# Two weights turned by VectorE in place of TensorE in a gated graph network (one core)

## The chip, the core and the metric

The kernel runs on one core of a Trainium2 chip. TensorE multiplies matrices into PSUM, VectorE and ScalarE do elementwise work, GpSimd small work, SyncE issues DMAs; 16 DMA engines carry them. The metric is the time of the whole program on the device in microseconds, the median of several runs.

## The reference

x is (16, 512, 256), adj (512, 512), all in float32. Three steps, then a residual with a layer norm:

```python
h = x
for _ in range(3):
    a = einsum('nm,bmd->bnd', adj, h)          # a_in and a_out are the same here
    av = concatenate([a, a], axis=-1)
    z = sigmoid(av @ w3.T + w3_b + h @ u3.T + u3_b)
    r = sigmoid(av @ w4.T + w4_b + h @ u3.T + u3_b)
    hv = tanh(av @ w5.T + w5_b + (r * h) @ u5.T + u5_b)
    h = (1 - z) * h + z * hv
out = layernorm(x + h)                         # over the last axis, eps 1e-5
```

w3, w4 and w5 are (256, 512), u3 and u5 (256, 256). Because both halves of av are the same, the kernel works with the sum of a weight's two column halves, (256, 256).

## The kernel before

**Tiling.** Two batch items, the slots s = 0 and 1, make a pair; 8 pairs. Each pair runs six units k (three steps of two slots, s = k % 2). The state of a slot is held transposed, hT (feature on the partitions, two halves j of 128x512), and in rows, nat. All products are made of split operands: a high part (`_hi`, a cast to fp32r by ScalarE) and a low part (`_lo`, the rest, subtracted by VectorE), three matmuls each (lines 442 to 444).

**TensorE's order in a unit:** u3 with the state (`old_state`), w4 and w3 with a, w5 with a, u5 with r h, then the adjacency product of the next unit (24 matmuls; the others have 12 each). All engines run their programs strictly in the order of the code, and wait for each other by semaphores.

**Start.** SyncE loads adj, x of the first slot, u3, w4, w3, w5, u5, and x of the second slot (line 331 in rows, line 332 as `x_mixed`, another order of the rows). A weight comes with its 256 rows in two blocks of 128 on the partitions; VectorE adds its column halves (`add_weight_halves`, line 844), TensorE turns it with four transposes of 128x128 against an identity (`prepare`, line 536, in the order of `PREP`), ScalarE casts it out of PSUM (`prepare_high`, 668), VectorE subtracts (`prepare_low`, 827). All five weights go that way.

**The second slot's start.** Its hT isn't made on TensorE. VectorE turns x_mixed in blocks of 32 by 32 (`transpose_x(0, 1)`, line 876, ahead of unit 0), SyncE moves the blocks with four DMAs into hT[1] (`move_x`, 309), ScalarE casts hT[1] (`x_state_hi`, 648) and VectorE subtracts (`state_low`, 815). Its rows are cast by `new_rows(p, 1)` (line 743), which is ScalarE's first work of every pair, and subtracted by `new_rows_low`, after which the adjacency product of unit 1 can begin. In unit 0 ScalarE's program reads: rows of the second slot, sigmoid for r, cast of r h, sigmoid for z, `x_state_hi` (line 765), tanh (`candidate`, 699), casts of a for unit 1 (`a_high`, 660). VectorE's `update` (line 880) follows the tanh: difference, gate and sum for both halves, then low part of a, turned blocks, low part of a, turned blocks.

Of the kernel before, what the change touches and what calls it, by code (L numbers as in the profile page):

```python
# [52 lines left out]
def gated_graph_steps_kernel(nc: bass.Bass, x, adj, w3_w, w3_b, u3_w, u3_b, w4_w, w4_b,  # L53
# [6 lines left out]
    P = 128  # L60
# [17 lines left out]
    def half(p, k, j):  # L78
        return 2 * UNITS * p + (2 * k + j + 1)
# [21 lines left out]
    with ctx:  # L101
        def sb(name, shape, dt=F32):
            return ctx.enter_context(nc.sbuf_tensor(name, shape, dt))

        def sem(name):
            return ctx.enter_context(nc.semaphore(name))
# [7 lines left out]
        def pair_of(name, shape, dt):  # L114
# [32 lines left out]
        nat = pair_of("nat", [P, NT * D], F32)  # L147
        hT = pair_of("hT", [P, DT, N], F32)
        y = pair_of("y", [P, NT, D], F32)
        w5_sum = sb("w5_sum", [P, DT, D])  # L150
        r_sb = sb("r_sb", [P, DT, N])
        z_sb = sb("z_sb", [P, DT, N])
        v_sb = sb("v_sb", [P, DT, N])
# [7 lines left out]


        adj_in = sb("adj_in", [P, NT, N])
        w_in = {"w3": v_sb, "w4": r_sb, "w5": z_sb,
                "u3": change[:, 0, :].rearrange("p (t d) -> p t d", t=DT),
                "u5": change[:, 1, :].rearrange("p (t d) -> p t d", t=DT)}
        w_sum = {"w4": rh[:, 0, :].rearrange("p (t d) -> p t d", t=DT),
                 "w3": rh[:, 1, :].rearrange("p (t d) -> p t d", t=DT),
                 "w5": w5_sum[:, :, :]}
        w_nat = {**w_sum, "u3": w_in["u3"], "u5": w_in["u5"]}  # L170

        banks = [ctx.enter_context(nc.psum_tensor(f"bank{i}", [P, N], F32)) for i in range(8)]

# [4 lines left out]
        chunk_bank = [v_bank, a_bank]  # L178
        tile_bank = row_bank + gate_bank
        PREP = [("adj", 0, 4), ("adj", 1, 5), ("adj", 2, 6), ("adj", 3, 7),  # L180
                ("u3", 0, 4), ("w4", 0, 6), ("w3", 0, 7), ("w5", 0, 0), ("u5", 0, 1)]
        SPLIT = {what: q + 1 for q, (what, i, bank) in enumerate(PREP)}


# [20 lines left out]

        warm_ready = sem("warm_ready")
        prep_hi = sem("prep_hi")
        r_ready = sem("r_ready")
        z_ready = sem("z_ready")
        v_ready = sem("v_ready")  # L210
# [90 lines left out]
        def _(sp):  # L301
# [24 lines left out]
            for tiles, loaded in ((slice(0, NT // HALVES), first_rows_loaded), (slice(NT // HALVES, NT), x_loaded[0])):  # L326
                sp.dma_start(x_in[0][:, tiles, :], x_rows[0][:, tiles, :]).then_inc(loaded, 16)
            sp.dma_start(adj_in[:, :, columns:N], adj_rows[:, :, columns:N]).then_inc(adj_loaded[1], 16)
            for w, src in (("u3", u3_w), ("w4", w4_w), ("w3", w3_w), ("w5", w5_w), ("u5", u5_w)):
                sp.dma_start(w_in[w][:, :, :], src.rearrange("(t p) i -> p t i", p=P)).then_inc(w_loaded[w], 16)  # L330
            sp.dma_start(x_in[1][:, :, :], x_rows[1]).then_inc(x_loaded[1], 16)
            sp.dma_start(x_mixed[1][:, :, :], x_mixed_rows[1]).then_inc(x_mixed_loaded[1], 16)
            move_x(0, 1)

            def move_last_x(p, s):
# [103 lines left out]
        def _(pe):  # L439
# [148 lines left out]
            old_state(0, 0)  # L588
            prepare_weight("w3")
            old_state(0, 1)  # L590
            pe.wait_ge(first_hT_ready, HALVES)
            prepare_weight("w5")
            prepare_weight("u5")
            pe.wait_ge(prep_lo, SPLIT["w4"])

            def pair(p, last):
                for k in range(UNITS):
                    s = k % SLOTS

                    if k > 0:  # L600
                        pe.wait_ge(h_lo_ready, half(p, k, 1))
                        pe.wait_ge(z_ready, half(p, k - 1, 1))
                        for j in range(HALVES):
                            old_state(s, j)

                    pe.wait_ge(a_lo_ready, half(p, k, 1))
                    for j in range(HALVES):
                        weigh(gate_bank[j], "w4", j, aT_hi, aT_lo, first=False).then_inc(r_done, 1)

                    if k == 0:  # L610
                        pe.wait_ge(prep_lo, len(PREP))
                    for j in range(HALVES):
                        pe.wait_ge(r_ready, half(p, k, j))
                        weigh(gate_bank[j], "w3", j, aT_hi, aT_lo, first=False, onto=True).then_inc(z_done, 1)

                    if last and k == UNITS - 1:
                        last_candidate(p)
                        continue
                    if k > 0:
                        pe.wait_ge(v_ready, half(p, k - 1, 1))  # L620
                    for j in range(HALVES):
                        weigh(v_bank[j], "w5", j, aT_hi, aT_lo, last=False)
                    pe.wait_ge(rh_lo_ready, half(p, k, 1))
                    for j in range(HALVES):
                        weigh(v_bank[j], "u5", j, rh_hi, rh_lo, first=False).then_inc(v_done, 1)
                    for j in range(HALVES):
                        adjacency(p, k + 1, j)
                if last:
                    last_rows(p, 1)
                else:  # L630

                    pe.wait_ge(h_lo_ready, half(p, UNITS, 1))
                    pe.wait_ge(z_ready, half(p, UNITS - 1, 1))
                    for j in range(HALVES):
                        old_state(0, j)
                    pe.wait_ge(v_ready, half(p, UNITS - 1, 1))
# [6 lines left out]
        def _(act):  # L643
# [54 lines left out]
            def pair(p, last):  # L698
# [37 lines left out]
                for k in range(UNITS):  # L736
                    s = k % SLOTS
                    if 0 < k <= LAST_STEP:
                        for j in range(HALVES):
                            act.wait_ge(h_ready, half(p, k - 1, j))  # L740
                            state_hi(p, k + 1, 1 - s, j)
                    elif k == 0:
                        new_rows(p, 1)
                    elif not last:
                        new_rows(p + 1, 0)
                    for j in range(HALVES):
                        act.wait_ge(r_done, half(p, k, j))
                        if k == 0 and j == 0:
                            act.wait_ge(bias_ready, 3)
                        nc.scalar.activation(r_sb[:, j, :], gate_bank[j][:, :], ACT.Sigmoid,  # L750
                                             bias=bias[:, 1, j:j + 1]).then_inc(r_ready, 1)
                    for j in range(HALVES):
                        act.wait_ge(rh_ready, half(p, k, j))
                        nc.scalar.copy(rh_hi[:, j, :], rh[:, j, :]).then_inc(rh_hi_ready, 1)
                    if 0 < k <= LAST_STEP:
                        act.wait_ge(nat_moved[1 - s], moved(p, k - 1))
                        for j in range(HALVES):
                            nc.scalar.copy(by_quads(nat_hi[1 - s], j),
                                           nat_half(nat[1 - s], j)).then_inc(nat_hi_ready, 1)
                    for j in range(HALVES):  # L760
                        act.wait_ge(z_done, half(p, k, j))
                        nc.scalar.activation(z_sb[:, j, :], gate_bank[j][:, :], ACT.Sigmoid,
                                             bias=bias[:, 0, j:j + 1]).then_inc(z_ready, 1)
                    if k == 0:
                        x_state_hi(p, 1)
                    if k == UNITS - 1 and not last:
                        x_state_hi(p + 1, 0)
                    if last and k == UNITS - 1:
                        last_candidate(p)
                        continue  # L770
                    candidate(k)
                    a_high(p, k + 1, 0)
                    if last and k == LAST_STEP:
                        last_rows_move(p, QUADS // 2)
                    a_high(p, k + 1, 1)
                    if last and k == LAST_STEP:
                        last_rows_move(p, QUADS // 2 + 1)
# [19 lines left out]
        def _(dve):  # L797
# [67 lines left out]
            a_low(0, 0, 0)  # L865
            prepare_low(SPLIT["w4"] - 1)
            a_low(0, 0, 1)
            add_weight_halves("w5")
            for q in range(SPLIT["w4"], len(PREP)):
                prepare_low(q)  # L870

            dve.wait_ge(bias_loaded, 16 * len(BIASES))
            for i, (a, b) in enumerate((("w3", "u3"), ("w4", "u3"), ("w5", "u5"))):
                nc.vector.tensor_tensor(bias[:, i, :], bias_in[:, BIASES.index(a), :],
                                        bias_in[:, BIASES.index(b), :], ALU.add).then_inc(bias_ready, 1)
            transpose_x(0, 1)
            dve.wait_ge(first_hT_ready, HALVES)

            def pair(p, first, last):
# [205 lines left out]
                for k in range(UNITS):  # L1085
# [14 lines left out]
                    if 0 < k <= LAST_STEP:  # L1100
                        for j in range(HALVES):
                            dve.wait_ge(nat_hi_ready, half(p, k + 1, j))
                            nc.vector.tensor_tensor(by_quads(nat_lo[1 - s], j), nat_half(nat[1 - s], j),
                                                    by_quads(nat_hi[1 - s], j),
                                                    ALU.subtract).then_inc(nat_lo_ready, 1)
                        state_low(p, k + 1, 1 - s)
                    if k == 0:
                        new_rows_low(p, 1)
                        state_low(p, 1, 1)
# [40 lines left out]
```

## Time and profile before

| | |
|---|---|
| median of 3 runs | 935.68 us (934.02 to 935.79) |
| the profiled execution | 935.39 us, span 933.3 us |
| TensorE busy | 925.9 us, 99% of the span |
| VectorE, ScalarE, GpSimd busy | 700.3, 412.9, 21.3 us |
| granted TensorE clock, mean | 0.997 |

The span is from the first to the last instruction in the profile. Times in the trace are us from the span's start. TensorE's busy time is of pipelined matmuls: each row of 0.39 us overlaps the next, and they start 0.227 us apart.

### The profile page before, as it was taken

Reading aid. Unit: us, or ns where it says so; the run is one execution under the profiler, and the core shown is the slowest. Engines: PE = TensorE matmul, PEld = TensorE weight load, DVE = VectorE, ACT = ScalarE, POOL = GpSimd, SP = SyncE. Lnnn points to the kernel's source line nnn. Section 1 sums busy time; section 2 is a strip of 40 time slices with the busy share of each in tenths; the row PEclk is TensorE's granted clock in tenths of the full one; section 3 lists DMA queues with packets and bytes.
Section 4 is the critical chain, followed back from the end, with each engine's and each line's share of the span. In section 5 each row is a group of like instructions: output and inputs, shape, how many; then the busy total and the mean of one; then the engine's idle time right before and its main releaser. Section 6 shows DMA issues by size and latency. Waiting matters only on the chain.

```text
span 933.3 us, 11414 instructions
## 1 busy us (share of the span) xinstructions
PE 925.9 (99%) x4126; PEld 768.2 (82%) x4126; DVE 700.3 (75%) x1188; ACT 412.9 (44%) x699; POOL 21.3 (2%) x30
## 2 busy tenths in 40 slices
PE   9999999999999999999999999999999999999997
PEld 8888888888888888888888888888888888888886
DVE  6767687776777677877788677876878777787687
ACT  5543454444444444444444454344444444345444
POOL 2000000000000000000000000000000000000001
PEclk9999999999999999999999999999999999999998
DMA  6321232222222231223212332124211341123212
GB/s 203 91 68 46 53 80 94 68 67 72 63 90 67 79 78 45 90 67 105 53 45 90 83 97 45 45 90 106 73 45 45 109 116 45 45 49 82 74 23 67
DMA packets 69311, 68.90 MB, mean 74 GB/s; under 512 B 5424, under 2 KB 64816, under 8 KB 69296
## 3 DMA queue, kind: packets, MB, share of 16 engines
q1 hardware_dynamic: 68704, 68.31, 26.8%
q10 hardware_dynamic: 432, 0.39, 0.1%
q8 instruction: 8, 0.13, 0.1%
q14 instruction: 7, 0.06, 0.0%
q0 software_dynamic: 160, 0.01, 0.0%
HBM read 19.40 MB, written 8.39 MB: 30 GB/s over the span
## 4 chain that ended last, share of the span: by engine, by line
PE 99%; DVE 0%; issue 0%; POOLq 0%; POOL 0%; ACT 0%; ACTq 0%
PE bank L444 32%; PE bank L442 32%; PE bank L443 32%; PE bank L544 1%; PE bank L550 0%; PE bank L498 0%; PE bank L505 0%; PE bank L512 0%; PE bank L521 0%; POOLq L101 0%; DVE hT L988 0%; POOL rstd L435 0%; DVE change L982 0%; ACT y L791 0%; DVE stats L996 0%
## 5 line engine op out<-in xcount | busy, mean ns | idle before, releaser
L1094 DVE TENSOR_TENSOR rh<-r_sb,hT 128x512 f32<-128x512 f32 x96 | 66.4, 693 | 111.2 <-ACT r_sb L750 111.0
L443 PE MATMUL bank<-adjT_lo,nat_hi 128*128 128x512 f32 x376 | 146.3, 389 | 0.0
L442 PE MATMUL bank<-adjT_hi,nat_hi 128*128 128x512 f32 x376 | 146.3, 389 | 0.0
L444 PE MATMUL bank<-adjT_hi,nat_lo 128*128 128x512 f32 x376 | 146.3, 389 | 0.0
L662 ACT CAST aT_hi<-bank 128x512 fp32r<-128x512 f32 x96 | 56.3, 587 | 197.1 <-PE bank L444 196.2
L750 ACT ACTIVATE r_sb<-bank,bias 128x512 f32<-128x512 f32 x96 | 66.0, 687 | 147.3 <-PE bank L444 147.3
L703 ACT ACTIVATE v_sb<-bank,bias 128x512 f32<-128x512 f32 x94 | 64.8, 689 | 130.3 <-PE bank L444 130.3
L888 DVE TENSOR_TENSOR change<-v_sb,hT 128x512 f32<-128x512 f32 x94 | 65.1, 692 | 63.0 <-ACT v_sb L703 63.0
L909 DVE STREAM_TRANSPOSE h_blocks<-hT 128x512 f32<-128x512 f32 x94 | 101.3, 1079 | 0.0
L443 PEld LDWEIGHTS bank<-adjT_lo,nat_hi 128*128 128x128 f32 x376 | 70.6, 188 | 14.7
L444 PEld LDWEIGHTS bank<-adjT_hi,nat_lo 128*128 128x128 f32 x376 | 70.6, 188 | 14.7
L442 PEld LDWEIGHTS bank<-adjT_hi,nat_hi 128*128 128x128 f32 x376 | 70.6, 188 | 14.6
L824 DVE TENSOR_TENSOR aT_lo<-bank,aT_hi 128x512 fp32r<-128x512 f32 x96 | 66.1, 688 | 19.4 <-ACT aT_hi L662 19.4
L442 PE MATMUL bank<-rh_hi,u5T_hi 128*128 128x512 f32 (+1 forms) x196 | 75.5, 385 | 0.0
L444 PE MATMUL bank<-aT_hi,w5T_lo 128*128 128x512 f32 (+1 forms) x196 | 75.4, 385 | 0.0
L443 PE MATMUL bank<-aT_lo,w5T_hi 128*128 128x512 f32 (+1 forms) x196 | 75.4, 385 | 0.0
L443 PE MATMUL bank<-rh_lo,u5T_hi 128*128 128x512 f32 (+1 forms) x196 | 75.4, 385 | 0.0
L442 PE MATMUL bank<-aT_hi,w5T_hi 128*128 128x512 f32 (+1 forms) x196 | 75.4, 385 | 0.0
L444 PE MATMUL bank<-rh_hi,u5T_lo 128*128 128x512 f32 (+1 forms) x196 | 75.4, 385 | 0.0
L442 PE MATMUL bank<-hT_hi,u3T_hi 128*128 128x512 f32 x192 | 74.9, 390 | 0.0
L442 PE MATMUL bank<-aT_hi,w4T_hi 128*128 128x512 f32 x192 | 74.8, 390 | 0.0
L442 PE MATMUL bank<-aT_hi,w3T_hi 128*128 128x512 f32 x192 | 74.8, 389 | 0.0
(110 smaller groups left out, 1734.9 us busy)
## 6 DMA issues: line engine op xcount, KB each, us to landing
nat<-h_blocks SPq DMA_DIRECT2D x186, 128.0 KB, 2.6
x_in<-in_x_dram SPq DMA_DIRECT2D x15, 512.0 KB, 4.2
x_mixed<-in_x_dram SPq DMA_DIRECT2D x15, 512.0 KB, 3.6
hT<-x_blocks SPq DMA_DIRECT2D x60, 128.0 KB, 2.7
x_res<-x_in SPq DMA_DIRECT2D x14, 512.0 KB, 3.5
out_dram<-y SPq DMA_DIRECT2D x14, 512.0 KB, 5.0
adj_in<-in_adj_dram SPq DMA_DIRECT2D x2, 512.0 KB, 5.2
x_mixed<-x_blocks SPq DMA_DIRECT2D x8, 128.0 KB, 2.9
```

Source lines behind the costliest of these rows:

```text
L442: nc.tensor.matmul(out, w_hi, m_hi, start=first, stop=False, skip_group_check=onto)
L443: nc.tensor.matmul(out, w_hi, m_lo, start=False, stop=False, skip_group_check=onto)
L444: return nc.tensor.matmul(out, w_lo, m_hi, start=False, stop=last, skip_group_check=onto)
L544: done = nc.tensor.transpose(banks[bank][:, n * P:(n + 1) * P], tile, ident[:, :])
L662: nc.scalar.copy(aT_hi[:, j, :], a_bank[j][:, :]).then_inc(a_hi_ready, 1)
L703: nc.scalar.activation(v_sb[:, j, :], v_bank[j][:, :], ACT.Tanh, bias=bias[:, 2, j:j + 1]).then_inc(v_ready, 1)
L750: nc.scalar.activation(r_sb[:, j, :], gate_bank[j][:, :], ACT.Sigmoid, bias=bias[:, 1, j:j + 1]).then_inc(r_ready, 1)
L824: nc.vector.tensor_tensor(aT_lo[:, j, :], a_bank[j][:, :], aT_hi[:, j, :], ALU.subtract).then_inc(a_lo_ready, 1)
L888: nc.vector.tensor_tensor(change[:, j, :], v_sb[:, j, :], hT[s][:, j, :], ALU.subtract).then_inc(diff_ready, 1)
L909: nc.vector.transpose(h_blocks[s][:, :].rearrange("p (b t d i) -> p d b t i", b=QUADS, t=NT, d=DT)[:, j], hT[s][:, j, :].rearrange("p (t j ...
L1094: nc.vector.tensor_tensor(rh[:, j, :], r_sb[:, j, :], hT[s][:, j, :], ALU.mult).then_inc(rh_ready, 1)
```

## The change

w5 and u5 leave `PREP`. SyncE loads each with four DMAs (`load_blocks`), one for each group of 32 partitions, in runs of 32 columns (128 bytes), into the y buffers, which are free at the start. Their place in SyncE's queue is the same; behind them the two loads of the second slot's x change places. VectorE adds w5's halves, turns both weights in 32 by 32 blocks with one instruction each, and casts and subtracts them (`turn`). w5 is handled before unit 0; u5 in the first pair's unit 0, behind the low parts of r h; `transpose_x(0, 1)` comes after it. TensorE waits for w5 and u5 each ahead of its first product with them. ScalarE casts the second slot's rows behind the high parts of r h, in every pair.

```diff
-        PREP = [..., ("u3", 0, 4), ("w4", 0, 6), ("w3", 0, 7), ("w5", 0, 0), ("u5", 0, 1)]
+        PREP = [..., ("u3", 0, 4), ("w4", 0, 6), ("w3", 0, 7)]
+            def load_blocks(w, src):
+                quads = src.rearrange("(b o) (d a i) -> a o d b i", o=QUAD, a=QUADS, i=QUAD)
+                columns = quads.shape[2]
+                for a in range(QUADS):
+                    sp.dma_start(blocks[w][a * QUAD:(a + 1) * QUAD, 0:columns * D].rearrange(
+                        "p (d b i) -> p d b i", d=columns, i=QUAD), quads[a]).then_inc(w_loaded[w], 16)
+            load_blocks("w5", w5_w)
+            load_blocks("u5", u5_w)
+            sp.dma_start(x_mixed[1][:, :, :], x_mixed_rows[1]).then_inc(x_mixed_loaded[1], 16)
             sp.dma_start(x_in[1][:, :, :], x_rows[1]).then_inc(x_loaded[1], 16)
-            sp.dma_start(x_mixed[1][:, :, :], x_mixed_rows[1]).then_inc(x_mixed_loaded[1], 16)
             move_x(0, 1)
...
-            pe.wait_ge(first_hT_ready, HALVES)
-            prepare_weight("w5")
-            prepare_weight("u5")
             pe.wait_ge(prep_lo, SPLIT["w4"])
...
+                    if k == 0:
+                        pe.wait_ge(turned_lo, 1)
                     for j in range(HALVES):
                         weigh(v_bank[j], "w5", j, aT_hi, aT_lo, last=False)
+                    if k == 0:
+                        pe.wait_ge(turned_lo, 2)
                     pe.wait_ge(rh_lo_ready, half(p, k, 1))
...
-                    elif k == 0:
-                        new_rows(p, 1)
-                    elif not last:
+                    elif k == UNITS - 1 and not last:
                         new_rows(p + 1, 0)
...
                         nc.scalar.copy(rh_hi[:, j, :], rh[:, j, :]).then_inc(rh_hi_ready, 1)
+                    if k == 0:
+                        new_rows(p, 1)
...
-            add_weight_halves("w5")
-            for q in range(SPLIT["w4"], len(PREP)):
-                prepare_low(q)
+            prepare_low(SPLIT["w3"] - 1)
...
-            transpose_x(0, 1)
+            def turn(w, src, count):
+                nc.vector.transpose(turned[w].rearrange("p (b o) -> p b o", o=QUAD),
+                                    src.rearrange("p (b i) -> p b i", i=QUAD)).then_inc(w_turned, 1)
+                dve.wait_ge(w_turned, count)
+                nc.vector.tensor_copy(flat(wT_hi[w]), turned[w]).then_inc(turned_hi, 1)
+                dve.wait_ge(turned_hi, count)
+                nc.vector.tensor_tensor(flat(wT_lo[w]), turned[w], flat(wT_hi[w]),
+                                        ALU.subtract).then_inc(turned_lo, 1)
+            def turn_w5():
+                dve.wait_ge(w_loaded["w5"], 16 * QUADS)
+                nc.vector.tensor_tensor(block_sum, block_sum, turned["w5"], ALU.add).then_inc(blocks_summed, 1)
+                dve.wait_ge(blocks_summed, 1)
+                turn("w5", block_sum, 1)
+            def turn_u5():
+                dve.wait_ge(w_loaded["u5"], 16 * QUADS)
+                turn("u5", blocks["u5"][:, 0:DT * D], 2)
+            turn_w5()
             dve.wait_ge(first_hT_ready, HALVES)
...
                         state_low(p, k + 1, 1 - s)
+                    if first and k == 0:
+                        turn_u5()
+                        transpose_x(0, 1)
                     if k == 0:
                         new_rows_low(p, 1)
                         state_low(p, 1, 1)
```

## Rows read from the trace of the kernel before

**Rows 1.** The page: TensorE's busy time, and its granted clock in 40 slices.
```profile
PE 925.9 (99%) x4126; PEld 768.2 (82%) x4126; DVE 700.3 (75%) x1188; ACT 412.9 (44%) x699; POOL 21.3 (2%) x30
...
PEclk9999999999999999999999999999999999999998
```

**Rows 2.** Waits of TensorE in the whole span: who, times, longest.
```profile
PE bank L550 <- DVE warm L850: 1.1, 1, 1.1
PE bank L484 <- DVE hT L988: 0.9, 1, 0.9
```

**Rows 3.** Timeline of TensorE: start us, duration us, engine, line, operation, out<-in, count.
```profile
18.32 0.63 PE L544 MATMUL bank<-ident,w_sum 128*128 128x128 f32 x4
...
19.14 0.47 PE L442 MATMUL bank<-aT_hi,w4T_hi 128*128 128x512 f32 x1
...
21.99 0.44 PE L442 MATMUL bank<-aT_hi,w3T_hi 128*128 128x512 f32 x1
...
27.52 0.39 PE L442 MATMUL bank<-rh_hi,u5T_hi 128*128 128x512 f32 x1
...
38.40 0.39 PE L442 MATMUL bank<-aT_hi,w4T_hi 128*128 128x512 f32 x1
```

**Rows 4.** Timeline of TensorE: two groups of eight transposes, early and later.
```profile
5.07 1.91 PE L544 MATMUL bank<-ident,adj_in 128*128 128x128 f32 x8
...
10.51 1.03 PE L544 MATMUL bank<-ident,adj_in 128*128 128x128 f32 x8
```

**Rows 5.** Timeline of ScalarE; in brackets idle time before and its releaser.
```profile
17.10 0.59 ACT L672 CAST w3T_hi<-bank 128x512 fp32r<-128x512 f32 x1 [0.93 <-PE bank L544]
...
20.05 1.14 ACT L658 CAST nat_hi<-x_in 128x512 fp32r<-128x512 f32 x2
21.19 0.69 ACT L750 ACTIVATE r_sb<-bank,bias 128x512 f32<-128x512 f32 x1
...
28.07 1.14 ACT L646 CAST hT_hi<-hT 128x512 fp32r<-128x512 f32 x2 [1.97 <-DMA hT<-x_blocks]
...
39.96 0.69 ACT L750 ACTIVATE r_sb<-bank,bias 128x512 f32<-128x512 f32 x1 [2.46 <-PE bank L444]
...
140.94 1.14 ACT L646 CAST hT_hi<-hT 128x512 fp32r<-128x512 f32 x2 [1.01 <-DMA hT<-x_blocks]
```

**Rows 6.** Timeline of VectorE, the first 37 us.
```profile
5.59 0.43 DVE L852 CAST nat_hi<-x_in 128x512 fp32r<-128x512 f32 x1 [4.58 <-DMA x_in<-in_x_dram]
...
20.81 0.29 DVE L874 TENSOR_TENSOR bias<-bias_in 128x2 f32<-128x2 f32 x3
21.02 2.13 DVE L810 STREAM_TRANSPOSE x_blocks<-x_mixed 128x512 f32<-128x512 f32 x2
...
24.37 1.29 DVE L1098 TENSOR_TENSOR rh_lo<-rh,rh_hi 128x512 fp32r<-128x512 f32 x2
...
29.93 0.68 DVE L888 TENSOR_TENSOR change<-v_sb,hT 128x512 f32<-128x512 f32 x1
30.65 0.69 DVE L894 TENSOR_TENSOR change<-z_sb,change 128x512 f32<-128x512 f32 x1
...
33.79 0.68 DVE L824 TENSOR_TENSOR aT_lo<-bank,aT_hi 128x512 fp32r<-128x512 f32 x1
34.39 1.08 DVE L909 STREAM_TRANSPOSE h_blocks<-hT 128x512 f32<-128x512 f32 x1
```

**Rows 7.** DMA views of 23 to 32 and of 0 to 60 us; SyncE's timeline.
```profile
q1 hardware_dynamic: 1088, 0.52, 27.0%
...
q1 hardware_dynamic: 5988, 7.59, 40.5%
...
v_sb<-in_L_gnn_w_w_dram SPq DMA_DIRECT2D x1, 512.0 KB, 8.1
...
3.89 0.47 SPq L330 DMA_DIRECT2D v_sb<-in_L_gnn_w_w_dram  x1
```

**Rows 8.** Granted clock in slices near the end (start:end, length, TensorE busy, clock, DMA).
```profile
928.40:928.60 0.20, 0.00 (x0) 0.91 0.00 0
```

More of the change, by code:

```diff
@@ L149, in gated_graph_steps_kernel @@
         y = pair_of("y", [P, NT, D], F32)
-        w5_sum = sb("w5_sum", [P, DT, D])
         r_sb = sb("r_sb", [P, DT, N])
@@ L163, in gated_graph_steps_kernel @@
         adj_in = sb("adj_in", [P, NT, N])
-        w_in = {"w3": v_sb, "w4": r_sb, "w5": z_sb,
-                "u3": change[:, 0, :].rearrange("p (t d) -> p t d", t=DT),
-                "u5": change[:, 1, :].rearrange("p (t d) -> p t d", t=DT)}
+        w_in = {"w3": v_sb, "w4": r_sb,
+                "u3": change[:, 0, :].rearrange("p (t d) -> p t d", t=DT)}
         w_sum = {"w4": rh[:, 0, :].rearrange("p (t d) -> p t d", t=DT),
-                 "w3": rh[:, 1, :].rearrange("p (t d) -> p t d", t=DT),
-                 "w5": w5_sum[:, :, :]}
-        w_nat = {**w_sum, "u3": w_in["u3"], "u5": w_in["u5"]}
+                 "w3": rh[:, 1, :].rearrange("p (t d) -> p t d", t=DT)}
+        w_nat = {**w_sum, "u3": w_in["u3"]}
+        blocks = {w: y[i][:, :, :].rearrange("p t d -> p (t d)") for i, w in enumerate(("w5", "u5"))}
+        block_sum = blocks["w5"][:, 0:DT * D]
+        turned = {w: blocks[w][:, DT * D:2 * DT * D] for w in ("w5", "u5")}
         banks = [ctx.enter_context(nc.psum_tensor(f"bank{i}", [P, N], F32)) for i in range(8)]
@@ L180, in gated_graph_steps_kernel @@
         PREP = [("adj", 0, 4), ("adj", 1, 5), ("adj", 2, 6), ("adj", 3, 7),
-                ("u3", 0, 4), ("w4", 0, 6), ("w3", 0, 7), ("w5", 0, 0), ("u5", 0, 1)]
+                ("u3", 0, 4), ("w4", 0, 6), ("w3", 0, 7)]
         SPLIT = {what: q + 1 for q, (what, i, bank) in enumerate(PREP)}
@@ L207, in gated_graph_steps_kernel @@
         prep_hi = sem("prep_hi")
+        blocks_summed = sem("blocks_summed")
+        w_turned = sem("w_turned")
+        turned_hi = sem("turned_hi")
+        turned_lo = sem("turned_lo")
         r_ready = sem("r_ready")
@@ L328, in _ @@
             sp.dma_start(adj_in[:, :, columns:N], adj_rows[:, :, columns:N]).then_inc(adj_loaded[1], 16)
-            for w, src in (("u3", u3_w), ("w4", w4_w), ("w3", w3_w), ("w5", w5_w), ("u5", u5_w)):
+            for w, src in (("u3", u3_w), ("w4", w4_w), ("w3", w3_w)):
                 sp.dma_start(w_in[w][:, :, :], src.rearrange("(t p) i -> p t i", p=P)).then_inc(w_loaded[w], 16)
+            def load_blocks(w, src):
[7 more added lines that the diff above has]
+            sp.dma_start(x_mixed[1][:, :, :], x_mixed_rows[1]).then_inc(x_mixed_loaded[1], 16)
             sp.dma_start(x_in[1][:, :, :], x_rows[1]).then_inc(x_loaded[1], 16)
-            sp.dma_start(x_mixed[1][:, :, :], x_mixed_rows[1]).then_inc(x_mixed_loaded[1], 16)
             move_x(0, 1)
```

## The prediction

> **What bounds the kernel now.** I read first the page's busy shares and its clock line [rows 1]: TensorE is busy 925.9 of 933.3 us at the full clock. Then TensorE's own waits [rows 2]: only two, 1.1 us ahead of the warm-ups and 0.9 us near the end. In between the matmuls follow each other at one pitch, so the time is the start-up, a fixed number of matmuls and a short tail, and whatever is lost in the middle is never caught up. What the change can give is therefore TensorE time taken out of the start; what it can cost is any new wait there. So the rest is read from three timelines of the first 45 us: TensorE [rows 3], ScalarE [rows 5], VectorE [rows 6], and the DMA view [rows 7].
>
> One pitch is used below. From the first matmul of u5 at 27.52 to the first of w4 in unit 1 at 38.40 lie 12 of u5, 24 of the adjacency and 12 of u3, 48 in 10.88 us [rows 3]: 0.227 us each, 2.72 for 12, 5.44 for 24.
>
> **What is removed.** The eight transposes of w5 and u5 (the first four are shown) lie on TensorE from 18.32 to w4's start at 19.14 [rows 3], 0.82 us, with about 0.04 of hand-over in front of them; w4's own operands were ready before that: w3's cast at 17.10 on ScalarE [rows 5] is already that of a later weight. In the new order w4 starts at 18.28. The other gain is small: ScalarE's two casts of the second slot's rows at 20.05 pushed the first sigmoid to 21.19 [rows 5], and w3 started at 21.99, which is 2.85 after w4, not 2.72. Casts moved behind r h leave about 0.1. Saving on TensorE: 0.82 + 0.04 + 0.1 = about 0.95 us. Unhindered, u5 would start at 26.57 in place of 27.52 and w4 of unit 1 at 37.45 in place of 38.40 [rows 3].
>
> **The moved casts in the loop.** They cost nothing there. In a later pair, at 140.94, ScalarE sat idle 1.01 us before the casts of the second state, waiting for the transfer of hT [rows 5]; the moved casts, 1.14 us, fill that idle time and run over by about 0.15 us, ahead of a tanh that waits for its own matmuls. If that cover were gone it would be 0.2 us in each of 8 pairs; I take 0.
>
> **What VectorE gets.** A sum (0.69, as the product at 30.65), a turn of 128x512 (2.13 for two, 1.07 each, at 21.02), a cast from SBUF (0.43, at 5.59) and a subtraction (0.69) for w5, the last three again for u5. Each waits for the one before. The rows at 29.93 and 30.65 give 0.72 from a 0.69 us operation to one that depends on it, while independent ones follow at 0.60 (1.29 for two at 24.37). So w5 takes 0.72 + 1.10 + 0.46 + 0.60 = 2.88 us to the next instruction's start, u5 2.16. Turns with packed blocks are in no row; the strided ones stand in, 1.07, with 0.69 (an element-wise operation on as many elements) as the other end. That changes the sum by 0.4 at most, since w5's turn has room.
> The Trainium skill (Vector Engine (DVE) Microarchitecture Reference, 3.8 The reshape front-end and per-opcode configuration) says a transpose sustains one element per cycle and lane. By that rule a packed turn would cost what an element-wise operation does, and the sum would be 0.4 us less; the row of strided turns does not show it.
>
> **VectorE's line, step by step.** Without w5's sum, w3's low part starts when its cast is there, 17.10 + 0.59 = 17.7, the biases come at about 18.33 and take 0.21 (20.81 to 21.02 [rows 6]). w5 starts at 18.54 and leaves VectorE at 21.42. TensorE needs w5 at about 23.85, so this is hidden, by 1.7 us. The sigmoids come 1.56 us after w4's start (39.96 against 38.40) and six matmuls later, at 19.84 and 21.20. So r h is made at 21.42 and 22.02, its high parts follow on ScalarE, and its low parts occupy VectorE from 22.8 to 24.0 (1.29 for two, back to back [rows 6]). u5 then runs 24.0 to 26.16, its last result at 26.25, ahead of TensorE's 26.57. No wait there, with 0.3 us of room.
>
> **What is queued behind it.** transpose_x(0, 1) now comes after u5: 26.16 + 2.13 = 28.3, where it ended at 23.15. This is 5.15 us later, and behind it hangs a chain: SyncE's four moves to hT, ScalarE's casts of hT, and only then, in ScalarE's program order, tanh of unit 0. In the profile of before ScalarE already sat idle 1.97 us for that transfer [rows 5]. From rows: end of the turn to the cast 28.07 - 23.15 = 4.92; cast to VectorE's first difference 29.93 - 28.07 = 1.86; to the first low part of a 33.79 - 29.93 = 3.86; the blocks at +0.60 (34.39) and the second low part at +1.01 more (1.08 less the 0.07 by which independent instructions overlap), 0.69 long and 0.05 to TensorE [rows 6]. Sum 4.92 + 1.86 + 3.86 + 1.61 + 0.74 = 12.99 us. In before that chain would have allowed w4 of unit 1 at 36.1, 2.3 us ahead of need. Now it allows it at 28.3 + 13.0 = 41.3. On the way TensorE also waits some tenths for the low rows and the second state, inside the same total. **Net: 41.3 - 38.4 = 2.9 us slower**, although TensorE has less to do. Its idle time just before w4 of unit 1 is about 41.3 - 37.9 = 3.4 us. Nothing behind gives it back [rows 2].
>
> **The clock.** At the end of the kernel, when TensorE has nothing left to do, the granted clock falls within the slice from 928.4 to 928.6 (mean 0.91) [rows 8] to 0.50, the lower of its two levels (1.2 GHz), soon after work that was already thin. The idle stretch above is longer. The start shows what the lower level costs: eight transposes take 1.91 us at 5.07 and 1.03 at 10.51 [rows 4], and the slow pitch lasts from 1.07 to about 6.8, 5.7 us, of which half is loss: 2.85 us at the most, 0 at the least. I take the middle, 1.4.
> The Trainium skill (TensorE: Matmul & The Clock Gate, Part 1: The HAM clock gate) says idleness brings the half rate back and work releases it; the trace's tail agrees with the first half, and this is the rule that speaks most against the change.
>
> **The loads.** w5 and u5 come in runs of 32 columns, 128 bytes: 4096 and 2048 packets in 8 DMAs in place of 2, ahead of the second slot's x. No row has such packets. The moves to hT show 27.0% of 16 engines over 9 us for 1088 packets of 512 bytes: 36 ns each. The first 60 us show 40.5% for 5988 packets of 1.27 KB: 65 ns each [rows 7]. A line through both gives 21 ns at 128 bytes; 36 (no cheaper than 512) is the near upper end, twice that the far one. w3 lands at 3.89 + 8.1 = 12.0 (issue and time to landing [rows 7]). From there 4096 x 21 / 16 = 5.4 us, w5 at 17.4; u5 2.7 later, 20.1. Needed are 18.5 and 24.0, so up to 25 ns for w5 costs nothing. x of the second slot, 1 MB at the mean rate of that stretch (16 x 1.27 KB in 65 ns), takes 3.4 us and is in by 23.5, before its turn at 26.2. The eight issues stand in SyncE's queue, which has no other work until the turn is done.
>
> **Sum.** +2.9 + 1.4 = +4.3 us on the profiled execution's 935.4: 939.7. The median of the three runs is 0.3 above that execution, so 940.0.
>
> **The rivals.**
> 1. The clock does not fall, or comes back at once: +2.9, 938.6. For it: the idle stretch is short and its place against the chip's own timing is not known.
> 2. Small packets are slow. At 36 ns w5 lands at 21.2 and u5 at 25.8; w5's steps end 2.7 later, r h 2.65, the turn of x ends at 30.9, w4 of unit 1 starts at 43.9, +5.5 and the clock, 942.3. At 72 ns u5 lands at 39.6, the turn ends at 43.9, +18.5, near 955. It decides from 25 ns on. For it: packets of 512 bytes already cost more than half of those of 1.27 KB; the destination is 32 partitions at a time. The Trainium skill (DMA: Bandwidth & Descriptors, Specifications) names 512 bytes as the least for line rate and a read-modify-write below; doubling the 21 ns by it would give this rival.
> 3. Not slower: the saving stands alone, -0.95, 934.7. Its mechanism is cover in the second slot's chain: with the turn of x over by 24.45 TensorE would never wait, by 25.4 the total would be even. Against it: VectorE's order puts 4.3 us of turns behind r h, and only a u5 step and turns far shorter than any row would do.
> 4. Half of it: some links overlap better than I add them, +0.5 to +1.8, about 937.
>
> **Chances.** Forecast 0.38, rival 1 0.17, rival 2 0.25, rival 3 0.08, rival 4 0.09, an unexplained gain 0.03. About 0.2%, 1.9 us, is what a measurement can tell from no change. Slower by more: 0.38 + 0.17 + 0.25 = 0.80; within: 0.17; faster: 0.03. The range, 936.5 to 947, leaves out rival 3 and the gain (0.11) below, and the slow end of rival 2 (some 0.08) above.
>
> **What would show it.** TensorE: no transposes of w5 and u5, w4 at about 18.3, no or little wait before w5 and u5, and one wait of 3 to 4 us before w4 of unit 1 released by VectorE's low part of a. VectorE: the turn of x ending near 28.3. ScalarE: idle some 6 us before the hT casts. DMA: packets of 128 bytes at about 21 ns. Clock: one stretch at 0.5 near 41 us. Wrong, if the first wait stands before w5 (loads), or if no TensorE wait exceeds 1 us.

## The result and the profile after

The changed kernel takes **939.19 us** (median of 6 runs, 939.09 to 940.60) against 935.16 us of the kernel before (6 runs, 933.90 to 935.79). That is 4.0 us or 0.43% slower by the medians; the ratio of the runs is 1.0049, with a 95% interval of 1.0039 to 1.0059. The forecast was +4.3 us. The profiled execution took 939.15 us, span 937.3 us. VectorE's busy time is 702.1 us (700.3 before), ScalarE's 411.4 (412.9), and TensorE has eight matmuls fewer.

TensorE's waits in the whole span, where [rows 2] had two lines:

```profile
PE bank L459 <- DVE aT_lo L842: 3.0, 1, 3.0
PE bank L567 <- DVE warm L868: 1.1, 1, 1.1
PE bank L501 <- DVE hT L1025: 0.9, 1, 0.9
```

There is one new wait, 3.0 us, once. The timeline of TensorE (start, duration, ..., in brackets the idle time before and its releaser) answers to [rows 3]:

```profile
18.32 0.39 PE L459 MATMUL bank<-aT_hi,w4T_hi 128*128 128x512 f32 x1
...
23.76 0.39 PE L459 MATMUL bank<-aT_hi,w5T_hi 128*128 128x512 f32 x1
...
26.48 0.39 PE L459 MATMUL bank<-rh_hi,u5T_hi 128*128 128x512 f32 x1
...
34.75 0.50 PE L459 MATMUL bank<-hT_hi,u3T_hi 128*128 128x512 f32 x1
...
37.42 0.39 PE L461 MATMUL bank<-hT_hi,u3T_lo 128*128 128x512 f32 x1
40.77 0.55 PE L459 MATMUL bank<-aT_hi,w4T_hi 128*128 128x512 f32 x1 [2.96 <-DVE aT_lo L842]
41.12 0.63 PE L460 MATMUL bank<-aT_lo,w4T_hi 128*128 128x512 f32 x1
```

Without the transposes w4 starts at 18.32 instead of 19.14, and u5 at 26.48 instead of 27.52: up to there TensorE is 1.04 us ahead. At w4 of unit 1 it is 2.37 us behind (40.77 against 38.40). From the second matmul behind the wait on they follow each other at 0.43 us, not 0.227 (41.12, 41.55, 41.97). The granted clock in slices (start:end, length, TensorE busy, clock, DMA share, GB/s) says why:

```profile
37.50:40.70 3.20, 0.30 (x2) 1.00 0.01 3
40.70:41.00 0.30, 0.23 (x1) 1.00 0.00 0
41.00:41.20 0.20, 0.20 (x2) 0.68 0.00 0
41.20:44.40 3.20, 3.20 (x9) 0.50 0.36 71
44.40:44.60 0.20, 0.20 (x2) 0.79 0.95 261
```

The clock stays at 1.00 through the idle stretch and falls to its lower level, 1.2 GHz, 0.3 us after the work has resumed; it stays there from 41.1 to 44.5. By w3 of unit 1 (45.20; 41.12 before) TensorE is 4.08 us behind: 2.37 by the wait less the saving, 1.71 by the clock. That is all of the difference of the spans, 937.3 - 933.3 = 4.0.

ScalarE and VectorE on the way there, answering to [rows 5] and [rows 6]:

```profile
19.88 0.69 ACT L766 ACTIVATE r_sb<-bank,bias 128x512 f32<-128x512 f32 x1 [2.07 <-PE bank L461]
...
32.75 1.14 ACT L664 CAST hT_hi<-hT 128x512 fp32r<-128x512 f32 x2 [7.23 <-DMA hT<-x_blocks]
```
```profile
18.56 0.68 DVE L905 TENSOR_TENSOR y<-y 128x512 f32<-128x512 f32 x1
19.28 0.71 DVE L895 STREAM_TRANSPOSE y<-y 128x512 f32<-128x512 f32 x1
20.02 0.43 DVE L898 CAST w5T_hi<-y 128x512 fp32r<-128x512 f32 x1
20.48 0.69 DVE L900 TENSOR_TENSOR w5T_lo<-y,w5T_hi 128x512 fp32r<-128x512 f32 x1
...
25.15 0.69 DVE L900 TENSOR_TENSOR u5T_lo<-y,u5T_hi 128x512 fp32r<-128x512 f32 x1
25.76 2.06 DVE L828 STREAM_TRANSPOSE x_blocks<-x_mixed 128x512 f32<-128x512 f32 x2
...
34.61 0.69 DVE L925 TENSOR_TENSOR change<-v_sb,hT 128x512 f32<-128x512 f32 x1
...
40.07 0.65 DVE L842 TENSOR_TENSOR aT_lo<-bank,aT_hi 128x512 fp32r<-128x512 f32 x1
```

The turn of x ends at 27.82 (23.15 before). ScalarE sits idle for 7.23 us until the second state has come by DMA (1.97 before), although the product that its tanh needs is finished on TensorE at about 29.4, when the adjacency product has just begun (29.2). From the end of the turn to w4 of unit 1 it is 12.95 us, in the links that the prediction added up.

The weights are no hindrance: VectorE has no idle time before w5's sum. SyncE, whose queue they fill (start, duration):

```profile
4.46 8.14 SPq L343 DMA_DIRECT2D y<-in_L_gnn_w_w_dram  x4
12.65 3.64 SPq L343 DMA_DIRECT2D y<-in_L_gnn_u_w_dram  x4
16.33 0.62 SPq L348 DMA_DIRECT2D x_mixed<-in_x_dram  x1
```

### The profile page after: what moved, and what is told of

Same layout as the page of the kernel before. It is cut to its first block, busy times and chain, and to the rows that moved or that the text cites. A ratio compares the mean times of both kernels' runs of the same rounds, so it can differ in the third digit from the quotient of the medians.

```text
span 937.3 us, 11413 instructions
## 1 busy us (share of the span) xinstructions
PE 927.0 (99%) x4118; PEld 768.7 (82%) x4118; DVE 702.1 (75%) x1192; ACT 411.4 (44%) x697; POOL 21.4 (2%) x30
## 4 chain that ended last, share of the span: by engine, by line
PE 97%; DVE 2%; DMA 0%; ACT 0%; SPq 0%; issue 0%; POOLq 0%; POOL 0%; ACTq 0%
PE bank L460 32%; PE bank L459 32%; PE bank L461 32%; PE bank L567 0%; PE bank L561 0%; DMA hT<-x_blocks 0%; SPq L322 0%; DVE x_blocks L828 0%; PE bank L515 0%; PE bank L522 0%; PE bank L529 0%; DVE hT L940 0%; DVE change L931 0%; DVE aT_lo L842 0%; DVE hT_lo L837 0%
## 5 line engine op out<-in xcount | busy, mean ns | idle before, releaser
L460 PE MATMUL bank<-aT_lo,w4T_hi 128*128 128x512 f32 x192 | 75.4, 393 | 0.0
L461 PE MATMUL bank<-aT_hi,w4T_lo 128*128 128x512 f32 x192 | 75.4, 393 | 0.0
```

The source lines that it names most:

```text
L460: nc.tensor.matmul(out, w_hi, m_lo, start=False, stop=False, skip_group_check=onto)
L461: return nc.tensor.matmul(out, w_lo, m_hi, start=False, stop=last, skip_group_check=onto)
```

## The experiments

A start of the kernel isn't the same in all executions (last section), so the traces are compared by the distance from w4 of unit 0 to w4 of unit 1 on TensorE; it leaves out what happens before. The kernels with the weights turned by VectorE save the transposes ahead of it, 0.82 to 0.86 us (w4 at 18.32 and 18.28 in the changed kernel and in e1, at 19.14 in before, three traces whose early transposes have the same slow pitch).

The medians need a caution of their own. The device time is longer than the span by 1.8 to 1.9 us in every execution of e1, e2 and e9, but by 1.8 to 2.9 us in those of before beside e1 and e2, and by up to 3.1 beside e9. A median set against before's flatters these kernels. By the median of the spans, e1, e2, e3 and e5 are 2.5, 1.0, 2.8 and 1.9 us above before, e9 0.4 above and e8 0.6 below, and this agrees better with the distances (e1's traced execution is one of its short ones).

| kernel | w4, unit 0 | w4, unit 1 | distance | median (before beside it) |
|---|---|---|---|---|
| before | 19.14 | 38.40 | 19.26 | 935.16 |
| changed | 18.32 | 40.77 | 22.45 | 939.19 (935.16) |
| e1_x_turn_first | 18.28 | 38.60 | 20.32 | 936.99 (935.21) |
| e2_x_turn_before_u5 | 17.28 | 38.08 | 20.80 | 935.51 (935.21) |
| e3_filled_wait | 17.34 | 39.87 | 22.53 | 937.41 (935.21) |
| e5_x_turn_late | 18.37 | 39.16 | 20.79 | 936.53 (935.21) |
| e4_casts_alone | 18.40 | 37.62 | 19.22 | 934.77 (934.87) |
| e6_u5_cast_on_scalar | 17.93 | 39.05 | 21.12 | 934.92 (934.87) |
| e7_sum_on_gpsimd | 18.06 | 38.54 | 20.48 | 934.36 (934.87) |
| e9_x_loaded_first | 17.51 | 38.08 | 20.57 | 934.92 (934.77) |
| e8_x_loaded_first_all | 17.61 | 37.12 | 19.51 | 934.08 (934.77) |
| e10_second_look (as e1) | 18.01 | 41.32 | 23.31 | 937.99, once (935.99, once) |
| e11_third_look (as e1) | 17.41 | 40.24 | 22.83 | 936.91, once (935.99, once) |

**The theory**: the loss is the late turn of x (a chain of 13 us that ends at w4 of unit 1) and the clock that falls behind the wait it makes. **The rivals**: the block loads or the turned weights cost by themselves; the 4 us are all in the wait and something behind it.

### The late turn alone, in the kernel before

```diff
-            transpose_x(0, 1)
...
+                    if first and k == 0:
+                        transpose_x(0, 1)
                     if k == 0:
                         new_rows_low(p, 1)
```

> The kernel before, with only the turn of the second slot's x moved behind the low parts of r h of the first unit 0; weights as before, turned on TensorE. Theory: the turn ends near 27.0, the chain of 12.95 us allows w4 of unit 1 at 39.95 against 38.40: +1.5 us, 936.7 (0.5 to 1.5 more if the clock falls in the wait of 1.5 us). Rival (the turn of x has cover): 935.2.

Measured: 936.53 us, ratio 1.0015 (1.0006 to 1.0025), the distance 20.79, which is 1.53 more than in before. The one new wait of TensorE in this kernel, and VectorE's turn:

```profile
39.16 0.50 PE L442 MATMUL bank<-aT_hi,w4T_hi 128*128 128x512 f32 x1 [1.39 <-DVE aT_lo L824]
```
```profile
24.13 2.10 DVE L810 STREAM_TRANSPOSE x_blocks<-x_mixed 128x512 f32<-128x512 f32 x2
```

The turn ends at 26.23, and w4 of unit 1 starts 12.93 us later. So the chain makes a loss without any block load, any turned weight or moved cast. Its wait of 1.39 us did not lower the clock, which is 1.00 in every slice from 24 to 48 us.

### The turn of x ahead of u5's

```diff
                     if first and k == 0:
-                        turn_u5()
                         transpose_x(0, 1)
+                        turn_u5()
```

> The changed kernel with two neighbours swapped in unit 0: the turn of x ahead of u5's turn. Theory: the turn of x ends at 26.0, so the chain of 12.95 us allows w4 of unit 1 at 38.95; u5's low part ends at 27.8 and TensorE waits 1.3 us for it; the rest of the wait before w4 is some tenths, the clock stays 1.00; +0.55 us, total 935.7. If the loss did not follow the end of the turn of x, it would stay near 939.2.

Measured: 935.51 us, 1.0005 (0.9995 to 1.0015). By the swap of two neighbours the kernel is 3.7 us faster than the changed one. What is left of the loss is 0.3 us by the medians and 0.7 by the distance (20.80 less 19.26 and the 0.86 saved). The turn ends at 25.04, w4 of unit 1 starts at 38.08, 13.04 us later. TensorE's only new wait is the one for u5, and it is about as expected:

```profile
PE bank L459 <- DVE u5T_lo L900: 1.3, 1, 1.3
```

### The turn of x ahead of unit 0

```diff
             turn_w5()
+            transpose_x(0, 1)
...
                         turn_u5()
-                        transpose_x(0, 1)
```

> The changed kernel with one thing undone: the turn of the second slot's x stands again ahead of unit 0, directly behind w5's turn; u5's turn stays behind the low parts of r h. Theory (the late turn of x is the whole loss): x is turned by 23.1, the second slot's chain allows w4 of unit 1 at 36.1 and binds nothing; VectorE instead reaches u5 later, its low part ends near 27.5 against TensorE's 26.5, a wait of 1.0 us; clock 1.00 throughout; w4 of unit 1 at 38.5, total 935.3, 0.1 from before. Rival (block loads or turned weights themselves cost): still 938 or more.

The trace is as expected: x turned by 23.16, TensorE waits 0.9 us for u5, distance 20.32, and this execution took 935.27 us. But the median is 936.99, and the ten times lie between 935.15 and 938.44, four under 936 and six over 936.9. The loads and the turned weights do not cost 4 us, and yet something in this kernel costs up to 3 us in some executions. A candidate is in SyncE's rows above: the load of x_mixed is issued at 16 to 17 us, behind 11.8 us of block issues, and is now needed at 21.1.

### The same with x loaded first

```diff
+            sp.dma_start(x_mixed[1][:, :, :], x_mixed_rows[1]).then_inc(x_mixed_loaded[1], 16)
             load_blocks("w5", w5_w)
             load_blocks("u5", u5_w)
-            sp.dma_start(x_mixed[1][:, :, :], x_mixed_rows[1]).then_inc(x_mixed_loaded[1], 16)
...
+            transpose_x(0, 1)
             turn_w5()
-            transpose_x(0, 1)
```

> The kernel whose turn of x stands ahead of unit 0 (its ten times lay between 935.15 and 938.44) with one more edit: SyncE issues the load of the second slot's x for the turn ahead of the eight block loads, and VectorE turns x ahead of w5. Theory A (the scatter comes from that load, which stood behind 11.6 us of SyncE's block issues and landed at 21.1 to 22.3 against VectorE's need at 21.1): the scatter is gone, all times within about 1.5 us of each other, median +0.2 from before; TensorE waits 0.9 us for u5's low part; w4 of unit 0 to w4 of unit 1 takes 20.3 us. Theory B (the clock falls in some executions during the 0.9 us wait for u5): the same scatter, up to 938.

Measured: 934.92 us, 1.0003 (0.9994 to 1.0012), eleven times between 934.05 and 935.62. The scatter is gone and nearly all of the loss (0.15 us is left by the medians, 0.4 by spans and distance), while the wait for u5 is still there (1.2 us in this trace). That speaks for the load and against a clock that falls in the wait for u5.

Then the kernel e1 once more, twice, for a trace of a long execution:

> The kernel with the turn of x ahead of unit 0 and its load behind the block loads, unchanged, for another trace: six of its ten times were 1.7 to 3.2 us above the others, and its first trace is of a short execution. Theory A: in a long one VectorE waits 1 us or more for x_mixed ahead of its turn, TensorE over 2 us for u5's low part, and the clock falls once in that wait (1 to 1.7 us more). Theory B: no wait for x_mixed; the clock falls in the 0.9 us wait for u5. A time under 936 shows neither.

> The same kernel once more, for the same question: by theory A a wait of VectorE for x_mixed of 1 us or more goes with a time over 936.9, by theory B the clock alone.

Both came out long, 937.99 and 936.91 us. VectorE's and TensorE's rows of the first, and its clock:

```profile
22.18 2.08 DVE L828 STREAM_TRANSPOSE x_blocks<-x_mixed 128x512 f32<-128x512 f32 x2 [1.29 <-DMA x_mixed<-in_x_dram]
```
```profile
28.65 0.50 PE L459 MATMUL bank<-rh_hi,u5T_hi 128*128 128x512 f32 x1 [2.32 <-DVE u5T_lo L900]
```
```profile
30.00:31.00 1.00, 1.00 (x4) 0.58 0.00 0
31.00:32.00 1.00, 1.00 (x4) 0.50 0.00 0
```

This agrees with theory A: VectorE waits 1.29 us for the load, TensorE 2.32 us for u5 in place of 0.94, and from 1.5 us behind that wait the clock is at its lower level for some 3.4 us. In the second the two waits are 0.84 and 1.88 us, a little under the 1 and 2 us expected, with a time just above 936.9, and the clock falls as well, 1.1 us behind the wait. The distance grows from 20.32 to 23.31 and 22.83: in the first by 1.38 of longer wait and about 1.6 of clock. A load that came 1.29 us late cost 3.0 us, one that came 0.84 us late 2.5.

### The wait filled with matmuls

```diff
+    FILL = 13
...
+                    if first and k == 1:
+                        for _ in range(FILL):
+                            nc.tensor.matmul(row_bank[0][:, :], adjT_hi[:, 0, 0:P], adjT_hi[:, 0, :])
                     pe.wait_ge(a_lo_ready, half(p, k, 1))
```

> The changed kernel; TensorE multiplies 13 times 128x512 into a bank nobody reads, in the first pair's unit 1 between u3 and w4 (2.95 us at the full pitch), where it would be idle 2.96 us; nothing it delivers is used, and for that TensorE's first pair is written out ahead of its loop. Theory (the second part of the loss, 1.7 us, is the clock at its lower level): w4 of unit 1 still starts at 40.8, the clock stays 1.00, total 937.5. Rival (the wait alone, and something behind it, makes the 4 us): 939.2.

Measured: 937.41 us, 1.0026 (1.0015 to 1.0036); by the medians 1.8 us less than the changed kernel, by giving TensorE more work.

```profile
36.71 3.11 PE L623 MATMUL bank<-adjT_hi 128*128 128x512 f32 x13
39.87 0.50 PE L460 MATMUL bank<-aT_hi,w4T_hi 128*128 128x512 f32 x1
40.20 0.39 PE L461 MATMUL bank<-aT_lo,w4T_hi 128*128 128x512 f32 x1
```

The distance, 22.53, is that of the changed kernel (22.45), so the wait is as long; but the matmuls behind it follow at the full pitch (0.23 us here, 0.43 there), and the granted clock is 1.00 from 24 to 48 us. The medians also hold the varying start, so the traces are the better measure: from w4 of unit 0 to w3 of unit 1 it is 25.38 us here (17.34 to 42.72) and 26.88 in the changed kernel (18.32 to 45.20), 1.5 us less. The two parts of the loss are thus taken apart: 1.5 to 1.8 us of clock, 2.2 to 2.5 us of chain net of the saving.

### The moved casts alone

```diff
-                    elif k == 0:
-                        new_rows(p, 1)
-                    elif not last:
+                    elif k == UNITS - 1 and not last:
                         new_rows(p + 1, 0)
...
                         nc.scalar.copy(rh_hi[:, j, :], rh[:, j, :]).then_inc(rh_hi_ready, 1)
+                    if k == 0:
+                        new_rows(p, 1)
```

> The kernel before, with only ScalarE's casts of the second slot's rows moved behind the high parts of r h, in every pair. Theory: the first sigmoid for r comes at 20.8 and w3 starts 0.1 us earlier; the loop is unchanged; -0.1 us, 935.1, which a measurement can't tell from none. Rival (the moved casts delay the second state in every pair): 0.15 to 0.2 us in 8 pairs, +1.2 to +1.6.

Measured: 934.77 against 934.87, 0.9999 (0.9990 to 1.0008), distance 19.22 (19.26 before), and TensorE has the two waits of [rows 2] and no other. The moved casts cost nothing that the measurement can see in eight pairs.

### Looking for a version that keeps the saving

With x turned first, VectorE has too much to do before u5 is needed. The next kernel gives u5's cast to ScalarE and turns u5 in the time in which VectorE waits anyway for ScalarE's casts of r h:

```diff
                 nc.vector.tensor_tensor(rh[:, j, :], r_sb[:, j, :], hT[s][:, j, :], ALU.mult)...
+                    if first and k == 0:
+                        turn_alone("u5", blocks["u5"][:, 0:DT * D])
...
+                    if first and k == 0:          # ScalarE, behind the casts of r h
+                        act.wait_ge(w_turned, 2)
+                        nc.scalar.copy(flat(wT_hi["u5"]), turned["u5"]).then_inc(turned_hi, 1)
```

> The changed kernel, with the turn of x directly behind w5's, u5 turned by VectorE between r h and its low parts (where it waits for ScalarE), u5's cast on ScalarE behind those of r h, and u5's low part behind those of r h. ScalarE's first pair is written out ahead of its loop. Theory: u5's low part ends at 26.9, TensorE waits 0.45 us for it and nowhere else; of the 0.95 us saved 0.5 is left: 934.7. Rival: another wait takes the rest, 935.2 or more.

Measured: 934.92 against 934.87 (1.0009, 1.0000 to 1.0018), twelve times between 934.41 and 938.29. The miss is in VectorE's timeline:

```profile
22.29 2.10 DVE L833 STREAM_TRANSPOSE x_blocks<-x_mixed 128x512 f32<-128x512 f32 x2 [1.50 <-DMA x_mixed<-in_x_dram]
```

VectorE waits 1.50 us for the load of x, TensorE then 1.7 us for u5. This execution took 935.87 us, 0.95 more than the median, so its waits are longer than the usual ones. The next kernel adds w5's sum on GpSimd:

```diff
+            pool.wait_ge(w_loaded["w5"], 16 * QUADS)
+            nc.gpsimd.tensor_tensor(block_sum, block_sum, turned["w5"], ALU.add).then_inc(blocks_summed, 1)
```

> As the kernel with u5's cast on ScalarE, and the sum of w5's halves on GpSimd, which is idle from 12.7 us on. Theory: VectorE's line is 0.7 us shorter, u5's low part ends at 26.2, TensorE has no wait in the start, the whole saving of 0.95 us is left: 934.2. Rival: GpSimd's sum takes over 3 us after w5 has landed (about 15.5) and delays everything behind it; 935 or more.

Measured: 934.36 against 934.87, 0.9997 (0.9988 to 1.0005). VectorE is done with w5 earlier and waits 1.63 us for the same load; TensorE waits 1.1 us for u5. The median is near the 934.2 that was expected, but the expected reason, no wait at all, is not what the trace shows: that it came so near is luck. (The traced execution, 935.38 us, is again one of the longer ones.) GpSimd's sum was short (1.29 us), and shows when w5 had landed, 17.0:

```profile
16.96 1.29 POOL L436 TENSOR_TENSOR y<-y 128x512 f32<-128x512 f32 x1 [5.01 <-DMA y<-in_L_gnn_w_w_dram]
```

The last kernel has all of it and x loaded first:

> As the kernel with w5's sum on GpSimd and u5's cast on ScalarE, with the load of the second slot's x for the turn issued ahead of the eight block loads and its turn ahead of w5's. Theory: VectorE no longer waits 1.6 us for that load; u5's low part ends by 26.0, TensorE has no wait between w4 of unit 0 and w4 of unit 1 (19.2 us, as in the kernel before), and the 0.86 us of transposes are left as gain: -0.9 us, 934.0. Rival: w5 lands 0.6 to 1.5 us later for it, at 18.4, GpSimd's sum ends at 19.7 or later and VectorE's line again ends behind TensorE's need: a wait for u5 of 0.3 us or more.

Measured: 934.08 against 934.77, ratio 0.9996 (0.9986 to 1.0005). The distance is 19.51, and TensorE's one wait for u5 is short:

```profile
PE bank L503 <- DVE hT L1040: 0.9, 1, 0.9
PE bank L461 <- DVE u5T_lo L924: 0.2, 1, 0.2
```

Both the theory and the rival came partly true: w5 landed at 19.2, GpSimd's sum made VectorE wait 0.2 us, and TensorE waits 0.2. What is left of the saving is 0.86 - (19.51 - 19.26) = 0.6 us by the trace, 0.7 by the medians. The interval does not tell it from no change. Set each against the kernel before beside it, it is faster than the changed kernel by 4.7 us; that it beats the kernel before is likely and not shown.

## Why the prediction was right

**The saving.** Forecast 0.95 us on TensorE up to u5, measured 27.52 - 26.48 = 1.04, of it 0.82 transposes. The sigmoid for r came at 19.88 (forecast 19.84), w3 2.72 us after w4. The tenth that the prediction put down to the moved casts is not theirs alone: with only the casts moved (e4) w3 comes 2.81 us after w4 (21.21 - 18.40), 0.04 less than before.

**VectorE's line.** w5's sum at 18.56 (18.54), u5's low part done at 25.84 (26.25), the turn of x at 27.82 (28.3). Of the half microsecond 0.36 is u5's packed turn, 0.71 us where the sum took the strided 1.07, and 0.07 the turn of x, 2.06 where it took 2.13. Here the other end that the prediction gave, 0.69, was the right one, and the rule cited from the Trainium skill (Vector Engine (DVE) Microarchitecture Reference, 3.8) holds for packed blocks: 0.71 us for 512 elements per lane, as long as an elementwise operation on as many.

**The chain.** Forecast 12.99 us from the end of the turn of x to w4 of unit 1. Measured 12.95, and in the experiments 12.93, 13.04 and 13.0 (e5, e2, e3): 28.07 - 23.15 and the other links were added from a kernel in which they didn't bind, and they held because nothing in them overlaps. Forecast net +2.9, measured +2.37; the difference is again for the most part the packed turn.

**The clock.** Forecast 1.4 us, between 0 and 2.85; measured 1.71 in the trace and 1.5 to 1.8 by the filled wait. It was the weakest number of the sum, a middle between bounds, and rival 1 was its absence; that it came within 0.3 us is luck. By the Trainium skill (TensorE: Matmul & The Clock Gate, Part 1) idleness brings the half rate back and work releases it; the slices above agree, with 0.50 from 41.2 to 44.4. Idle stretches of 2.96, 2.32 and 1.88 us (changed kernel, e10, e11) were followed by it, those of 1.39 (e5) and 1.74 us (e6) were not. Five traces are too few to say what decides it, and in the kernel before TensorE is idle nowhere between two stretches of work for more than 0.9 us [rows 2], so the prediction could give it no more than a chance.

**The sum.** +4.3 forecast against +4.0 measured looks better than its terms were: the chain's share came out 0.5 us under the forecast and the clock's 0.3 us over it, and the two errors partly cancel.

**The loads.** Forecast 21 ns for a packet of 128 bytes. The DMA view of the changed kernel from 13 to 17.5 us:

```profile
q1 hardware_dynamic: 3778, 0.47, 94.9%
```

16 engines x 4.5 us x 0.949 / 3778 = 18 ns. In e7, where GpSimd waits for it, w5 had landed at about 17.0 (forecast 17.4, needed 18.5), and in the changed kernel VectorE doesn't wait for it at 18.56, so rival 2 fell. The Trainium skill (DMA: Bandwidth & Descriptors, Specifications) puts line rate at 512 bytes and more: the 0.47 MB in 4.5 us are 104 GB/s, far under the 385 GB/s of bulk loads that the same engines reached in this kernel from 8 to 10 us, so the rule agrees in direction. It just did not bind, because nobody waited for these bytes.

**A price that the prediction set too low.** "The eight issues stand in SyncE's queue, which has no other work until the turn is done" was true of the changed kernel, but the issues take 11.8 us and hold up the load of the second slot's x behind them. It becomes the bound as soon as the turn of x is put back where it was (e1, e6, e7).

**Rival 3**, cover in the second slot's chain, fell by e5: there is cover of 2.3 us and not more. Rival 4, links that overlap better than they were added, fell too: the chain is 12.95 us long where 12.99 was forecast. Rival 1, the chain without the clock, is what e3 made by the filled wait: +2.2 us by the medians, 2.5 by the traces, where the prediction had +2.9.

## What to carry to other kernels

When a step is moved in an engine's program, price what stands behind it, not the step: the turns of u5 were free, and the turn of x that had to queue behind them cost 4 us. A chain that doesn't bind can be added up link by link from the trace, and its slack compared with the delay before anything is built. And a wait on TensorE can cost more than its length: about 1.7 us more in the three traces in which the clock fell behind it, 0.1 to 0.2 in the others (the 12 matmuls behind the wait, 2.72 us long in before, take 2.86 in e5 and 2.90 in e6).

## What the hardware showed that was not expected

**The start varies by about 1 us between executions.** The same eight transposes of adj, in the kernel before and in the one with two turns swapped:

```profile
5.07 1.91 PE L544 MATMUL bank<-ident,adj_in 128*128 128x128 f32 x8
```
```profile
4.88 1.04 PE L561 MATMUL bank<-ident,adj_in 128*128 128x128 f32 x8
```

The change of pitch comes before these transposes in one execution and behind them in the other, and w4 of unit 0 is at 18.28 in one kernel with the early transposes at the slow pitch (e1) and at 17.28 in the other (e2), with no difference in the program ahead of it. The clock column shows 1.00 for both from the first microsecond, so only the pitch tells. What decides it is not shown. A difference of 1 us in a span can be this and nothing else, which is why the distances above begin at w4.

**Turns in VectorE depend on the stride.** 128x512 in packed 32 by 32 blocks takes 0.71 us. The turn of x, which reads and writes elements 16 bytes apart, takes 1.03 to 1.07 us, and that of the state, which only reads them so, 1.08 ([rows 6]).
